# Fused two-layer transformer, eight cores: fp32 first tile, moved weighings, VectorE sums, order of scores and look-ahead products

## The chip, the cores and the metric

One Trainium2 chip, all 8 NeuronCores in two dies of four. Every core runs the same program. The metric is the device time of the slowest core, in microseconds, lower is better.

## The reference, cut to what matters

`x` is [2, 2048, 512] fp32, `cond` is [2, 512]. Two layers follow each other.

```python
# layer 0: modulation from the condition, attention in windows of 128, 8 heads of 64
ada = silu(context) @ W_ada + b_ada                # shift, scale, gate, twice
x = rmsnorm(group_x) * scale1 * (1 + sc_msa) + sh_msa
q, k, v = split(x @ W_qkv + b_qkv)                 # per window; rope on q and k
attn = softmax(q @ k.T / 8); o = attn @ v          # per window and head
x = res + g_msa * (o @ W_out + b_out)
h = gelu(modulated_rmsnorm(x) @ W_ff1 + b_ff1) @ W_ff2 + b_ff2
x = x + g_mlp * h
# layer 1: full attention over 2048 tokens, 16 heads of 32
h = gamma * layernorm(x) + beta                    # gamma, beta from the condition
att = softmax(q @ k.T) / sqrt(512)
h1 = (att @ v) @ Wp.T + bp + x
out = gamma * layernorm(h1) + beta + h1
```

## The kernel before, in words

Each core takes one batch element, rotated so that its own 512 rows come first, computes layer 0 and the keys and values of layer 1 for all 2048 tokens, and the full attention of layer 1 for its 512 rows. There are five phases, one function each: window_attention (to about 310 us), feed_forward, project_qkv (to 808), full_attention (808 to 1012) and output. Every phase has one program for each engine, and each engine runs the phases in turn. Waits are written by hand with semaphores. Precise products are made as a triple of fp32r products (L72 to L74): operand and weights are each split in a rounded part and a remainder, hi and lo. ScalarE rounds the weights (round_hi, L139), VectorE subtracts (rest_lo, L144). The remainder lies where the raw weights lay.

**Start of the window stage.** SP issues the loads in order: tiles 0 and 1, the two modulation parts that are needed at once (shift and scale, in halves), the q weights, the bias rows, the k weights, cos and sin, the v weights, a further modulation part and the output weights. VectorE weighs the two urgent parts with silu(cond), TensorE sums them, and the results are columns in `cols` (L493 to L496). Behind that, ScalarE rounds the q weights and scales tile 0 into `hf` (affine, L394), VectorE and GpSimd each make half of the q weights' remainder (first_rest, L266), VectorE splits tile 0 into hh and hl (split_rows, L557 and L559), and TensorE projects.

**Steps of the window stage.** The stage is a pipeline of 20 steps over 16 tiles: in step s tile s is normalised and turned, tile s-1 is projected to q, k and v (project, 12 products each) and rotated (L605 to L615), tile s-2 has its scores (L711), maxima (L585), exponentials (L424), scaling (L599), transposes (L724) and value products (L745), and tile s-3 its output projection. TensorE goes in this order: transposes of rotated q and k (L697), q product, scores, k product, v product, transposes of the probabilities, turn of the next tile (L685), output projection, value products, a job. Scores wait for the attention remainder `ol` (L567), which VectorE makes first in its step.
The other six modulation parts are weighed by VectorE over the condition (weigh, L549 and L550: one product and three multiply-adds of 128x512), one at the end of each of steps 1 to 6 (WEIGH_AT). Eight jobs (JOB_AT) sum them on TensorE at the end of steps 2 to 9, and VectorE finishes them (finish_job).

**Full attention.** Four items (groups of 4 heads) with 16 key tiles each. For a tile, TensorE makes 4 scores (L1677) in a ring of 3 PSUM banks, and ScalarE 4 exponentials (L1611) into a ring of 4 probability tiles. In the first three items the value products (L1698, 8 records a tile) are made for two tiles at a time behind score 1 of every even tile (PAIR_AT); in the last item for each tile. Between the scores lie look-ahead products (L1117), which make the maxima of later items: VectorE reduces each (L1136), in a ring of 3 banks. PER_TILE holds how many a tile has; one stands before score 1, one before score 2, the rest before score 3:

```python
PER_TILE = ([3, 3, 3, 4] * 4 + [3, 3, 1, 1, 1] + [3] * 11 + [3, 3, 1, 1, 1] + [3, 4, 3, 4, 4, 4, 3, 3, 1])
```

The row sums of the probabilities come in two ways. For the tiles in PE_SUMS, TensorE multiplies them with a column of constants (L1682, 8 records). The other tiles are added elementwise on GpSimd (L1590, 128x2048) into `acc`, which TensorE sums once at the end. In the last item VectorE adds tiles 2 and 3 (L1648), and TensorE takes that in at tile 10. The last item's sums were on TensorE for tiles 6, 9, 12, 14 and 15. In the last item VectorE also makes the reciprocals (L1621), scaling (L1625) and split (L1634, L1636) of the item before, and TensorE makes one triple of the output projection in each tile from 4 on.

**Output.** The last item's values are scaled, projected, and normalised; four stores.

## Time and profile before

| | us |
|---|---|
| timed runs | 1033.63, 1151.23, 1045.92; median 1045.92 |
| profiled execution | 1031.82 |
| its span on the slowest core | 1030.0 |
| spans of the cores | 1023.7 to 1030.0, mean granted clock 0.995 to 0.998 |
| TensorE busy | 981.3 (95%) |
| VectorE, ScalarE, GpSimd busy | 617.1, 423.3, 325.9 |

The profile shows one execution on its slowest core. Times are counted from the span's start. Of TensorE, matmuls (PE) and weight loads (PEld) have records of their own; a plain fp32 matmul has two. Matmul records overlap, so their pitch is shorter than their duration.

### The profile page before, as it was taken

To read this page: it belongs to the slowest core of one execution; us is meant where nothing else is said; L and a number is where in the kernel's file an instruction comes from. 1 tells how busy PE (TensorE), PEld (TensorE's weight loads), DVE (VectorE), ACT (ScalarE), POOL (GpSimd) and SP (SyncE) were. 2 spreads that over 40 slices of the span, in tenths; PEclk is the share of its full clock that TensorE was granted. 3 is DMA by queue.
4 is the path that set the end of the run, shared out by engine and by line. 5 is a ranking of instruction groups with operands and counts; after the bars stand their busy time and mean duration, and the time that the engine had idled before them with its cause. 6 is when DMAs were issued, how large, how long until landed. Compare 5 with 4: busy or idle time off the path is not lost.

```text
span 1030.0 us, 13392 instructions; the slowest of 8 cores (1023.7 to 1030.0 us)
## 1 busy us (share of the span) xinstructions
PE 981.3 (95%) x5045; PEld 717.7 (70%) x5045; DVE 617.1 (60%) x935; ACT 423.3 (41%) x1003; POOL 325.9 (32%) x217
## 2 busy tenths in 40 slices
PE   2899999999999999999999999999999999999997
PEld 2677787777877887888788788887788644444343
DVE  3787878688764554242424336447889867566604
ACT  2444444555653431221212122244432566666663
POOL 1111110112111132020202202032320499998892
PEclk9999999999999999999999999999999999999998
DMA  8704010412215501100110141187687307010101
GB/s 256 250 23 143 31 63 31 147 46 71 60 62 146 202 11 52 52 21 1 52 62 10 52 133 41 37 143 190 145 167 171 78 1 151 4 41 2 52 1 41
DMA packets 44106, 83.44 MB, mean 81 GB/s; under 512 B 4330, under 2 KB 4798, under 8 KB 43843
## 3 DMA queue, kind: packets, MB, share of 16 engines
q1 hardware_dynamic: 41636, 77.96, 27.7%
q10 hardware_dynamic: 2406, 4.63, 2.1%
q8 instruction: 40, 0.66, 0.3%
q14 instruction: 24, 0.20, 0.1%
HBM read 58.84 MB, written 15.80 MB: 72 GB/s over the span
## 4 chain that ended last, share of the span: by engine, by line
PE 80%; DVE 10%; DMA 4%; ACT 2%; issue 2%; SPq 1%; POOL 0%; DVEq 0%; ACTq 0%
PE psum L72 18%; PE psum L74 18%; PE psum L73 18%; PE psum L1677 6%; PE psum L1117 6%; PE psum L1698 5%; PE psum L1682 2%; DMA win_wqkv_raw<-in_w_qkv 2%; DMA all_kst<-qkv_fl 2%; PE psum L711 2%; PE psum L745 1%; PE psum L697 1%; PE psum L724 1%; ACT win_pr L424 1%; DVE all_mx L1136 1%
## 5 line engine op out<-in xcount | busy, mean ns | idle before, releaser
L1136 DVE TENSOR_REDUCE all_mx<-psum 128x1 f32<-128x512 f32 x256 | 161.6, 683 | 50.8 <-PE psum L1117 50.0
L1590 POOL TENSOR_TENSOR l_acc<-l_acc,l_prob 128x2048 f32<-128x2048 f32 x34 | 158.5, 4660 | 13.5 <-ACT l_prob L1611 9.6
L1611 ACT ACTIVATE l_prob<-psum 128x512 f32<-128x512 f32 x256 | 130.9, 614 | 64.1 <-PE psum L1677 63.7
L912 ACT ACTIVATE ff_g<-psum,l_cols 128x512 f32<-128x512 f32 x64 | 44.0, 689 | 246.7 <-PE psum L74 246.7
L948 DVE CAST ff_gh<-ff_g 128x512 fp32r<-128x512 f32 x64 | 34.8, 544 | 173.3 <-ACT ff_g L912 170.8
L72 PE MATMUL psum<-l_rows_hi,l_w_lo 128*128 128x512 f32 x208 | 82.7, 397 | 1.3 <-DVE l_w_lo L144 1.3
L72 PE MATMUL psum<-win_wqkv_hi,win_hl 128*128 128x512 f32 x192 | 80.9, 421 | 2.7 <-DVE win_hl L559 1.9
L73 PE MATMUL psum<-l_rows_lo,l_w_hi 128*128 128x512 f32 x208 | 81.3, 391 | 0.0
L74 PE MATMUL psum<-l_rows_hi,l_w_hi 128*128 128x512 f32 x208 | 81.3, 391 | 0.0
L73 PE MATMUL psum<-win_wqkv_lo,win_hh 128*128 128x512 f32 x192 | 77.5, 404 | 0.0
L74 PE MATMUL psum<-win_wqkv_hi,win_hh 128*128 128x512 f32 x192 | 77.2, 402 | 0.0
L1117 PE MATMUL psum<-all_kst,all_qst 96*128 96x512 f32 x192 | 74.6, 407 | 1.8 <-DVE all_mx L1136 0.9
L72 PE MATMUL psum<-ff_w_hi,ff_gl 128*128 128x512 f32 x192 | 75.7, 394 | 0.0
L74 PE MATMUL psum<-ff_w_hi,ff_gh 128*128 128x512 f32 x192 | 74.9, 390 | 0.0
L73 PE MATMUL psum<-ff_w_lo,ff_gh 128*128 128x512 f32 x192 | 74.7, 389 | 0.0
L348 POOL TENSOR_TENSOR win_var<-win_ss,all_eps 128x1 f32<-128x1 f32 x20 | 5.8, 288 | 215.6 <-ACT win_sq L381 215.6
L1677 PE MATMUL psum<-all_qst,all_kst 98*128 98x512 f32 x192 | 73.1, 427 | 0.8 <-ACT l_prob L1611 0.8
L424 ACT ACTIVATE win_pr<-psum,win_negmax 128x128 f32<-128x128 f32 x128 | 45.0, 378 | 57.5 <-DVE win_negmax L585 57.5
L1698 PE MATMUL psum<-l_prob,l_v 128*32 128x512 f32 x512 | 62.7, 595 | 0.0
L1677 PEld LDWEIGHTS psum<-all_qst,all_kst 98*128 98x128 f32 x192 | 34.7, 188 | 35.5 <-ACT l_prob L1611 26.5
L904 POOL TENSOR_TENSOR ff_xo<-ff_xo,ff_xres 128x512 f32<-128x512 f32 x16 | 20.7, 1322 | 100.2 <-DVE ff_xo L999 100.2
L893 POOL TENSOR_TENSOR ff_var<-ff_ss,all_eps 128x1 f32<-128x1 f32 x12 | 5.5, 462 | 143.5 <-ACT ff_xn L933 143.5
(227 smaller groups left out, 2127.4 us busy)
## 6 DMA issues: line engine op xcount, KB each, us to landing
ff_w_raw<-in_w_ff SPq DMA_DIRECT2D x5, 1024.0 KB, 17.2
win_xres<-in_x SPq DMA_DIRECT2D x16, 256.0 KB, 2.9
x<-win_xo SPq DMA_DIRECT2D x16, 256.0 KB, 2.0
ff_xw<-x SPq DMA_DIRECT2D x16, 256.0 KB, 2.6
ff_xres<-x SPq DMA_DIRECT2D x16, 256.0 KB, 4.6
x<-ff_xo SPq DMA_DIRECT2D x16, 256.0 KB, 2.0
qkv_xw<-x SPq DMA_DIRECT2D x16, 256.0 KB, 6.0
all_kst<-qkv_fh SPq DMA_DIRECT2D x16, 256.0 KB, 7.6
```

The lines of the kernel that those rows point to most:

```text
L72: pe.matmul(out, lhs[1], rhs[0], start=start, stop=False)
L73: pe.matmul(out, lhs[0], rhs[1], start=False, stop=False)
L74: return pe.matmul(out, lhs[0], rhs[0], start=False, stop=stop)
L424: e = act.activation(pr[:, h], score(h), ACT.Exp, bias=negmax[:, 4 * (h % 2) + h // 2:4 * (h % 2) + h // 2 + 1], accum_out=sums[:, h:h + 1])
L912: act.activation(g[:, c_ % 2], ps_f[c_ % 2], ACT.Gelu_apprx_tanh, bias=cols[:, COL["b_ff1"] + c_:COL["b_ff1"] + c_ + 1]).then_inc(gelu_don ...
L948: dve.tensor_copy(gh[:, p], g[:, p]).then_inc(gh_done, 1)
L1117: pe.matmul(self.bank(at), qst[0:96, h, t * P:(t + 1) * P], kst[0:96, h, block * D:(block + 1) * D], start=True, stop=True).then_inc(self. ...
L1136: dve.tensor_reduce(self.mx[:, p, col:col + 1], self.bank(at), AX.X, ALU.max).then_inc(self.done, 1)
L1590: pool.tensor_tensor(a, first, prob[:, kt % RING], ALU.add).then_inc(pool_done, 1)
L1611: act.activation(prob[:, kt % RING, h], ps_st[:, count(item, U, HG * kt + h) % BANKS, :], ACT.Exp).then_inc(exp_done, 1)
L1677: pe.matmul(ps_st[:, n % BANKS, :], kst[item % 3][:, h, kt * P:(kt + 1) * P], qst[item % 3][:, h, :], start=True, stop=True).then_inc(scor ...
L1698: mm = pe.matmul(ps_o[HD * h:HD * h + HD, :], v[kt // 8][:, item, kt % 8, HD * h:HD * h + HD], prob[:, kt % RING, h, :], start=kt == 0, st ...
```

## The change

1. The first token tile isn't split any more. ScalarE scales it into `hf_first` (in the space of `xo`), and TensorE projects it with plain fp32 products of the raw weights (project_first), which need only the loaded chunk. The weights are split behind it on VectorE; first_rest goes. The k weights are loaded ahead of the bias rows, and the loads of tiles 2 and 3 move from ScalarE's queue to SP's, behind the v weights. The turn of tile 1 follows the first tile's q product. Rounding and remainder of the output weights move from step 1 to step 2.
2. The weighings move from the ends of steps 1 to 6 into steps 2 to 7, behind the row maxima.
3. In tiles with value products of the pair, scores 2 and 3 follow directly behind those, and the look-ahead products come behind both.
4. In the last item, VectorE adds tiles 0 to 13, TensorE sums tiles 14 and 15 and VectorE's sum, and GpSimd adds none. The pass over VectorE's sum stands behind the last scores.

```diff
@@ -197,6 +197,7 @@
         xo = m.sb("xo", [P, 2, D])
+        hf_first = xo[:, 0].rearrange("p (c t) -> p c t", c=C)
         psum = common.psum
@@ -228,7 +229,7 @@
         part_loaded = [s(f"part_loaded{n}") for n in range(6)]
-        weighed, job_mm, made, half_lo = s("weighed"), s("job_mm"), s("made"), s("half_lo")
+        weighed, job_mm, made = s("weighed"), s("job_mm"), s("made")
@@ -236,7 +237,7 @@
         PARTS = [G0, SH1, SC1, G1, GAMMA, BETA]
-        WEIGH_AT = {1 + i: i for i in range(len(PARTS))}
+        WEIGH_AT = {2 + i: i for i in range(len(PARTS))}
         JOBS = [(G0, "row"), (SH1, "col"), (SC1, "col"), (G1, "row"), (GAMMA, "col"), (BETA, "col"), (GAMMA, "row"), (BETA, "row")]
@@ -258,12 +259,6 @@
         AT0 = {w: t for t, w in enumerate(ORDER)}
-
-        def first_rest(eng, chunks, sem):
-
-            eng.wait_ge(weights.hi_done, 1)
-            c = wqkv[0]
-            eng.tensor_tensor(c.lo[:, chunks], c.raw[:, chunks], c.hi[:, chunks].bitcast(F32), ALU.subtract).then_inc(sem, 1)
@@ -299,11 +294,14 @@
             weights.load(sp, 0)
+            weights.load(sp, 1)
             sp.dma_start(bqkv[:].rearrange("p a b -> p (a b)"), dram["b_qkv0"].partition_broadcast(P)).then_inc(const_loaded, 16)
-            weights.load(sp, 1)
             sp.dma_start(cos[:], dram["cos"]).then_inc(const_loaded, 16)
             weights.load(sp, 2)
+            for t in range(FIRST):
+                sp.wait_ge(xn_done, t + 1)
+                sp.dma_start(xw[:, t], dram["x"][(t + FIRST) * P:(t + FIRST + 1) * P, :]).then_inc(x_loaded[t], 16)
             sp.dma_start(staged[0][:], part_source(G0)).then_inc(part_loaded[0], 16)
@@ -361,7 +359,6 @@
                 spread(t)
-            first_rest(pool, slice(0, C // 2), half_lo)
             for s_ in range(STEPS):
@@ -383,15 +380,15 @@
 
-                wait(act, hl_done, t)
+                wait(act, hl_done, t - 1)
                 if w0 == 0:
-                    weights.round_hi(act, 0)
                     act.wait_ge(urgent_done, 3)
                 scale, shift = (SCALE0, SHIFT0) if w0 < N else (SCALE1, SHIFT1)
+                to = hf_first if w0 == 0 else hf
                 for c in range(C):
-                    a = act.activation(hf[:, c], ps_x[:, c * P:(c + 1) * P], ACT.Identity,
+                    a = act.activation(to[:, c], ps_x[:, c * P:(c + 1) * P], ACT.Identity,
                                        scale=column(cols, scale, c), bias=column(cols, shift, c))
@@ -437,14 +434,12 @@
             for t in range(FIRST):
-                act.wait_ge(xn_done, t + 1)
-                act.dma_start(xw[:, t], dram["x"][(t + FIRST) * P:(t + FIRST + 1) * P, :]).then_inc(x_loaded[t], 16)
-            for t in range(FIRST):
                 affine(t, t)
-                weights.round_hi(act, t + 1)
+                weights.round_hi(act, t)
+            weights.round_hi(act, 2)
             for s_ in range(STEPS):
                 step(s_)
-                if s_ == 1:
+                if s_ == 2:
                     weights.round_hi(act, 3)
@@ -494,8 +489,6 @@
             dve.scalar_tensor_tensor(made_col(SCALE0), made_col(SCALE0), 1.0, col("scale1"), ALU.add, ALU.mult).then_inc(urgent_done, 1)
-
-            first_rest(dve, slice(C // 2, C), weights.lo_done)
@@ -555,7 +548,7 @@
                 dve.tensor_copy(to_h, hf[:]).then_inc(hh_done, 1)
-                wait(dve, hh_done, t + 1)
+                wait(dve, hh_done, t)
                 dve.tensor_tensor(to_l, hf[:], to_h.bitcast(F32), ALU.subtract).then_inc(hl_done, 1)
@@ -575,7 +568,8 @@
                     if w1 == 0:
-                        weights.rest_lo(dve, 2)
+                        weights.rest_lo(dve, 0)
+                        split_rows(1, 1)
                 for t, w0 in stage0(s_ - 1)[1:]:
@@ -584,6 +578,8 @@
                                       negate=True).then_inc(max_done, 1)
+                if s_ in WEIGH_AT:
+                    weigh(WEIGH_AT[s_])
                 if live(w1, N):
@@ -613,6 +609,9 @@
                     dve.tensor_tensor(qkr[:], qkr[:], rot[:], ALU.add).then_inc(rope_done, 1)
+                    if w1 == 0:
+                        weights.rest_lo(dve, 1)
+                        weights.rest_lo(dve, 2)
                 for t, w0 in stage0(s_)[:1]:
@@ -625,17 +624,11 @@
                     finish_job(JOB_AT[s_])
-                if s_ in WEIGH_AT:
-                    weigh(WEIGH_AT[s_])
-
-            for t in range(FIRST):
-                split_rows(t, t)
-                if t == 0:
-                    weights.rest_lo(dve, 1)
+                if s_ == 2:
+                    weights.rest_lo(dve, 3)
+
             for s_ in range(STEPS):
                 step(s_)
-                if s_ == 1:
-                    weights.rest_lo(dve, 3)
@@ -670,12 +663,19 @@
             def project(w, p, n):
-                if w == 0:
+                if w == 1:
                     weights.wait_split(pe, n)
-                    pe.wait_ge(half_lo, 1)
                 for c in range(C):
                                 c == 0, c == C - 1)
+                mm.then_inc(qkv_mm, 1)
+
+            def project_first(n):
+
+                pe.wait_ge(weights.loaded[n], 16)
+                pe.wait_ge(affine_done, 1)
+                for c in range(C):
+                    mm = pe.matmul(ps_mm[:, n % 2, :], hf_first[:, c, :], wqkv[n].raw[:, c, :], start=c == 0, stop=c == C - 1)
                 mm.then_inc(qkv_mm, 1)
@@ -696,8 +696,11 @@
                         mm.then_inc(qkt_mm, 1)
-                if live(w1, N):
-                    wait(pe, hl_done, AT0[w1] + 1)
+                if w1 == 0:
+                    project_first(0)
+                    turn(1)
+                elif live(w1, N):
+                    wait(pe, hl_done, AT0[w1])
                     wait(pe, qkv_out, 3 * w1)
@@ -710,7 +713,11 @@
                     mm.then_inc(score_mm, 1)
-                if live(w1, N):
+                if w1 == 0:
+                    project_first(1)
+                    pe.wait_ge(qkv_out, 1)
+                    project_first(2)
+                elif live(w1, N):
                     wait(pe, gated_done, w1 - 2)
@@ -752,14 +759,13 @@
             urgent_parts()
-            turn(1)
             for s_ in range(STEPS):
 
-        more = dict(qkv_mm=(qkv_mm, 3 * N), gated=(gated_done, N), prt_out=(prt_out, 2 * N), rows=(hl_done, N + K),
+        more = dict(qkv_mm=(qkv_mm, 3 * N), gated=(gated_done, N), prt_out=(prt_out, 2 * N), rows=(hl_done, N + K - 1),
                     affine=(affine_done, N + K), x1=(x1_done, N), weights=next_weights, sems=m.sems)
@@ -1527,13 +1533,12 @@
 
-    PE_SUMS = [(4, 6, 9, 12, 15)] * END + [(6, 9, 12, 14, 15)]
-    DVE_SUMS = [()] * END + [(2, 3)]
+    PE_SUMS = [(4, 6, 9, 12, 15)] * END + [(KT - 2, KT - 1)]
+    DVE_SUMS = [()] * END + [tuple(range(KT - 2))]
     POOL_SUMS = [[k for k in range(KT) if k not in PE_SUMS[i] + DVE_SUMS[i]] for i in range(ITEMS)]
-    POOL_AT = [sum(len(k) - 1 for k in POOL_SUMS[:i]) for i in range(ITEMS + 1)]
-
-    POOL_END, DVE_END = KT - 1, 10
+    POOL_AT = [sum(max(len(k) - 1, 0) for k in POOL_SUMS[:i]) for i in range(ITEMS + 1)]
+
     DVE_OPS = len(DVE_SUMS[END]) - 1
@@ -1640,12 +1645,12 @@
 
-                    wait(dve, sum_mm, END)
+                    wait(dve, sum_mm, END - 1)
                     first = prob[:, mine[0] % RING]
                     wait(dve, dve_done, dve_after(kt) - 1)
-                    first = acc[:, (END + 1) % 2]
-                dve.tensor_tensor(acc[:, (END + 1) % 2], first, prob[:, kt % RING], ALU.add).then_inc(dve_done, 1)
+                    first = acc[:, END % 2]
+                dve.tensor_tensor(acc[:, END % 2], first, prob[:, kt % RING], ALU.add).then_inc(dve_done, 1)
@@ -1718,20 +1723,21 @@
                         sums(*tiles[m_])
-                if item == END and kt == POOL_END:
-                    wait(pe, pool_done, POOL_AT[ITEMS])
-                    add_sums(acc[:, END % 2], False, False)
-                if item == END and kt == DVE_END:
-                    wait(pe, dve_done, DVE_OPS)
-                    add_sums(acc[:, (END + 1) % 2], False, False)
                 if kt == 2 and item > 0:
                     values(*tiles[m_])
-                looks.tensor(pe, cut[1], cut[2])
-                score(item, kt, 2)
-                looks.tensor(pe, cut[2], cut[3])
-                score(item, kt, 3)
+                if n in PAIR_AT:
+                    score(item, kt, 2)
+                    score(item, kt, 3)
+                    looks.tensor(pe, cut[1], cut[3])
+                else:
+                    looks.tensor(pe, cut[1], cut[2])
+                    score(item, kt, 2)
+                    looks.tensor(pe, cut[2], cut[3])
+                    score(item, kt, 3)
+            wait(pe, dve_done, DVE_OPS)
+            add_sums(acc[:, END % 2], False, False)
             wait(pe, exp_done, count(END, U, U))
```

## Rows read from the trace of the kernel before

**Rows 1.** The page's chain of waits, shares of the span by engine.

```profile
PE 80%; DVE 10%; DMA 4%; ACT 2%; issue 2%; SPq 1%; POOL 0%; DVEq 0%; ACTq 0%
```

**Rows 2.** Timeline of the start: start, duration, engine, line, operation, idle before.

```profile
21.19 0.16 DVE L496 SCALAR_TENSOR_TENSOR l_cols<-l_cols 128x4 f32<-128x4 f32 x1
...
23.00 1.49 ACT L394 ACTIVATE win_hf<-psum,l_cols 128x128 f32<-128x128 f32 x4
...
27.62 0.79 PE L72 MATMUL psum<-win_wqkv_hi,win_hl 128*128 128x512 f32 x1 [1.90 <-DVE win_hl L559]
...
28.55 1.91 ACT L139 ACTIVATE win_wqkv_hi<-win_wqkv_raw 128x2048 fp32r<-128x2048 f32 x1 [4.06 <-DMA win_wqkv_raw<-in_w_qkv]
...
29.91 0.63 PE L74 MATMUL psum<-win_wqkv_hi,win_hh 128*128 128x512 f32 x1
...
32.84 0.50 PE L72 MATMUL psum<-win_wqkv_hi,win_hl 128*128 128x512 f32 x1
...
41.71 1.10 PE L697 MATMUL psum<-all_ident,win_qkr 128*128 128x128 f32 x8 [1.92 <-DVE win_qkr L615]
...
56.69 1.12 PE L666 MATMUL psum<-l_w_raw_hi,win_ones 128*128 128x512 f32 x2
```

**Rows 3.** Waits of TensorE from 41 to 300 us: total, times, longest.

```profile
PE psum L711 <- DVE win_ol L567: 4.8, 5, 1.8
```

**Rows 4.** Timeline of one step of the window stage.

```profile
78.09 2.33 DVE L550 SCALAR_TENSOR_TENSOR l_w_raw_hi<-l_w_raw_hi,win_silu 128x512 f32<-128x512 f32 x3
...
85.36 0.69 DVE L589 TENSOR_TENSOR win_qk<-psum,win_bqkv 128x512 f32<-128x512 f32 x1 [1.78 <-PE psum L74]
...
87.38 0.69 DVE L599 TENSOR_TENSOR win_pr<-win_pr,win_rsum 128x512 f32<-128x512 f32 x1
...
87.98 1.03 PE L724 MATMUL psum<-all_ident,win_pr 128*128 128x128 f32 x8
```

**Rows 5.** Timeline of pairs of tiles in the full attention.

```profile
814.93 0.50 PE L1117 MATMUL psum<-l_kst,all_qst 96*128 96x512 f32 x1
...
818.77 1.92 PE L1698 MATMUL psum<-l_prob,l_v 128*32 128x512 f32 x16
...
824.44 1.07 PE L1682 MATMUL psum<-l_prob,all_scale 128*32 128x512 f32 x8
...
852.51 0.51 PE L1117 MATMUL psum<-l_kst,all_qst 96*128 96x512 f32 x1
...
853.05 4.28 DVE L1136 TENSOR_REDUCE all_mx<-psum 128x1 f32<-128x512 f32 x7 [2.72 <-PE psum L1117]
...
854.99 0.19 PEld L1117 LDWEIGHTS psum<-l_kst,all_qst 96*128 96x128 f32 x1 [0.27 <-DVE all_mx L1136]
...
866.43 0.40 PE L1117 MATMUL psum<-l_kst,all_qst 96*128 96x512 f32 x1
...
866.87 0.69 DVE L1136 TENSOR_REDUCE all_mx<-psum 128x1 f32<-128x512 f32 x1 [1.05 <-PE psum L1117]
```

**Rows 6.** Timeline of the full attention's last item.

```profile
953.97 6.56 DVE L144 TENSOR_TENSOR l_wp_lo<-l_wp_raw,l_wp_hi 128x2048 fp32r<-128x2048 f32 x1
...
966.18 3.38 DVE L1621 RECIPROCAL psum<-psum 128x256 f32<-128x256 f32 x2 [5.66 <-PE psum L1682]
...
971.23 2.29 DVE L1648 TENSOR_TENSOR l_acc<-l_prob 128x2048 f32<-128x2048 f32 x1 [0.94 <-ACT l_prob L1611]
...
975.24 0.96 PE L1677 MATMUL psum<-all_qst,all_kst 98*128 98x512 f32 x3
...
978.08 0.96 PE L1677 MATMUL psum<-all_qst,all_kst 98*128 98x512 f32 x3
...
981.74 0.96 PE L1677 MATMUL psum<-all_qst,all_kst 98*128 98x512 f32 x3
...
1006.36 1.06 PE L1682 MATMUL psum<-l_prob,all_scale 128*32 128x512 f32 x8
...
1007.69 1.06 PE L1682 MATMUL psum<-l_acc,all_scale 128*32 128x512 f32 x8 [0.27 <-POOL l_acc L1590]
```

## The prediction

> **What bounds the kernel now.** I read the page's chain of waits first, then the timeline of the stretches that the change touches, then the waits of TensorE in the window stage. The chain goes through TensorE for 80% of the span, through VectorE for 10% and DMAs for 4% [rows 1]. So an edit pays where it takes TensorE's own work or a wait of TensorE away. The profiled execution took 1031.82 us (span 1030.0 and 1.8 around it). The three timed runs were 1033.63, 1045.92 and 1151.23; their median is 14 us above the profiled one, so I work from the profiled one and keep that scatter in the upper end of the range.
>
> **Part 1, the first token tile in plain fp32.** Before [rows 2]: the modulation columns are ready at 21.35 (21.19 + 0.16), but ScalarE rounds the first weights until 23.1, scales the tile in 1.49 (23.00), VectorE splits it, and the first product starts at 27.62. From there the projections of tile 0 and the rotation bring the transposes of q and k to 41.71. After: ScalarE scales at 21.4, done at 22.9, and the product needs only that and the raw weights (landed by 21.2, when rounding began). It starts 4.7 us sooner.
> The products get dearer. A plain fp32 product of 128x512 is two records, 1.12 together at the high clock, of which some 0.2 is a tail the next overlaps: I take 0.9, against 3 x 0.24 = 0.72 for the split triple (15 products with two switches of 0.34 fill 3.84) [rows 2, 5]. Twelve of them are 10.8 at 2.4 GHz and 21.6 at 1.2 GHz. Before, the engine ran at the low level from 27.62 (six products start within 2.29, 0.46 each) and had the high one at 32.84 (0.50 for a record, 0.63 at 29.91), 5 us after its start. With the same delay the clock rises at 28: 5 us at the low level do 2.8 of the first four, the rest takes 1.1, q is ready at 29.0. The transposes of tile 1 take 0.6, k is ready at 33.2, v at 36.8. Then come v's bias (0.2 for the release and 0.6) and the last rotation (1.2): 38.9 against 41.71, **-2.8 us**.
> What hides the rest: the second weight chunk landed at 28.55, 768 KB of bias rows lay ahead of it and now lie behind, so it is there before 29; the bias rows are needed by VectorE at 29 and gate TensorE only at 33. VectorE has one split (2.29 for 128x2048, as the add of that size [rows 6]) and tile 1's split beside k's product, done at 33.1, and its two other splits behind the rotation, done near 43.5, when TensorE is still in tile 1's q product and scores. The loads of token tiles 2 and 3 move from ScalarE's queue behind the third chunk on SP's; SP's wait for the normalised tiles (13.4) is over by the time it reaches it, and the tiles are squared only after 40.
> Bounds: the low level through all of q and the transposes costs 1.4 more (-1.4). On the other side, tile 1's q product runs at the low level before as well, after 1.9 us without work ahead of 41.71; if the clock survives that gap now, 1.6 more is won (-4.4).
> The Trainium skill (TensorE: Matmul & The Clock Gate, section Part 1: The HAM clock gate) says that the array starts throttled and that sustained activity releases it. By it a denser and earlier start brings the release forward, and the trace agrees on the step (0.63 to 0.40 per record); what it says against this edit is that the dearer fp32 work now falls into the throttled time, which is the upper bound above.
>
> **Part 2, weighing of the modulation parts inside the step.** A weighing is one product of 0.5 and three multiply-adds of 2.33, 2.8 us of VectorE [rows 4]. At the step's end it delays the attention remainder, for which the scores wait: 4.8 us in five steps, the longest 1.8 (the first of them) [rows 3]. It moves behind the row maxima, where VectorE waits 1.78 for k (until 85.36). It overhangs by 1.0. From there VectorE is a chain without gaps to the second scaled half of the probabilities (starts 87.38, ends 88.07), which TensorE needs at 88.5, half a microsecond into its transposes at 87.98. So 1.0 of delay stalls TensorE by 0.5 in each of the five steps with weighings 1 to 5, and by the whole 1.0 in the first, where the rotation itself is the last to end: 3.5 added. Removed: four of the five waits, 3.0, and of the first only 0.5, as the split of the output weights (2.29) takes the old weighing's (2.8) place: 3.5. **Net 0**, between -3 (slack that I don't see hides all overhang) and +3 (the waits for the remainder stay).
>
> **Part 3, two scores directly behind the value products.** The look-ahead products write three banks, so the n-th waits for the reduction of the one three before. A reduction starts 0.44 after its product (866.43, 866.87), or 0.54 where that one is the first behind the value products (852.51, 853.05); it takes 0.69, and seven follow each other at 0.60. Released near 854.95, the sixth product's weights load at 854.99, and the product itself starts 0.1 later: 0.14 in all [rows 5]. Before, with seven look-aheads in a pair of tiles, the first is at 0 and its reduction at 0.54; the sixth can start at 0.54 + 2 x 0.60 + 0.69 + 0.14 = 2.57 and four products and a switch of 0.34 later the next value products start, 3.87 by the sum, 3.84 in the rows (814.93 to 818.77). After, the scores go at 0 and 0.34, the first look-ahead at 0.58, its reduction at 1.02, the sixth at 3.05, the end at 4.35: +0.5. With six look-aheads no such wait decides: before 3.82 (818.77 to 824.44 is 5.67, less 1.85 for the value products, 1.92 with their tail), of which 0.2 is waiting for ScalarE's exponentials; after, ScalarE starts 0.34 sooner and only the fourth look-ahead waits (until 1.85, nominally 1.78): 3.72, -0.1. By the kernel's list of look-aheads per tile there are 6 pairs with seven, 1 with eight, 10 with six and 6 with fewer. The first seven cost 4 x 0.5 and, where TensorE loses 0.2 already, 3 x 0.3; the ten give 1.0, one of the others 0.3. **+1.6 us**. Bounds: -3 (a pair has at most 0.1 to 0.2 of waits, 17 pairs) and +9.9 (the first look-ahead's 0.58 is paid in full in 17 pairs).
>
> **Part 4, the last item's sums.** A pass of column sums makes a tile of 2.84 (975.24 to 978.08) one of 3.66 (to 981.74) [rows 6]: 0.82. Three tile passes (6, 9, 12) and the pass over VectorE's old partial sum inside the loop go: 3.3. The pass over GpSimd's sum goes too, with the wait for it: tile 14's pass starts at 1006.36, the next only at 1007.69, 1.3 later, and it takes 0.9 itself; without it the values start 1.3 sooner. The new pass over VectorE's sum lies after the last scores, in a wait of 0.9 for the last exponentials. **-4.6 us**.
> Cover: VectorE now adds 13 times 2.29 (971.23), 29.8 us, beside reciprocals (3.38), a scaling and two splits of 128x512 (some 0.7 each, as in rows 4): 35.4 from 965.1, so not before 1000.5, and not before tile 13's exponentials (999.5) plus 2.3, 1001.8. TensorE asks near 1005.3. Until tile 5 VectorE lags; its add 4 ends at 979.9, the buffer is wanted for tile 8 at 983. If the adds end late, each microsecond counts in full.
> The first row of that group shows what could break this: a split of the same size took 6.56, with GpSimd busy (an add of 4.6 after the other). The Trainium skill (SBUF — State Buffer, section SBUF: two separate sides) says that a VectorE instruction with two SBUF inputs and a GpSimd one that reads SBUF lock each other out of a shared pair of ports, for the whole instruction. Here GpSimd ends at 965.0 and has no add left in the last item. At 6.56 each the thirteen would be 85 us, and the kernel some 50 us later; this is what the small chance of slower by over 2% stands for.
>
> **Sum.** -2.8 + 0 + 1.6 - 4.6 = -5.8: 1031.8 - 5.8 = **1026.0 us**.
>
> **Rivals.**
> A. The reductions behind the late look-aheads take the whole gain. Place: every pair with look-aheads in the first three items. For: the third reduction is already what the sixth product waits for. Against: six look-aheads leave 0.2 of slack. It decides once these too wait for the third reduction: 17 x 0.58 = 9.9 in place of 1.6, 1031.8 - 7.4 + 9.9 = 1034.3, slower than before.
> B. The clock stays up across the gap before tile 1's transposes (-1.6), the overhang of the weighings is hidden (-3), and scores sent early remove what TensorE waits in a pair (-3 in place of +1.6): 1026.0 - 9.2 = 1016.8. For: each is one wait with little under it. Against: a gap of the same length was followed by the low level before, and three bounds would have to meet.
> C. VectorE is late at the end: if its adds run 2.29 but start only behind the reciprocals and splits (972.4), they end at 1002.2, still in time; it takes 3.1 us more. With adds at 2.8, a sixth tile's lag reaches the ring and the end: 4 to 5 us given back, 1031.
> D. The fp32 tile brings nothing, as tile 1 waits for weights split late (last split at 43.5, its v product near 47): needs 3.5 us more than rows give; 1029.
>
> **How the numbers follow.** Forecast (1022 to 1030) 0.55, A 0.13, B 0.14, C 0.06, D 0.07, a time above 1036 from scatter between runs alone 0.05. The range: down to 1016 takes B in; up it takes C, D, A and the 10 us or so by which a plain run stood over the profiled one: 1016 to 1042. Over 2% (20.6 us, about what a measurement of this kernel can tell from no change) faster needs more than B: 0.03; slower by as much only VectorE's contended adds could make: 0.02; within 2%: 0.95.
>
> **What would show it.** Right: the first projection product near 22.9, transposes of q and k near 38.9; no wait of the window scores for the remainder after their first step, but one of the probability transposes of some 0.5; value-to-value periods longer by 0.5 in pairs with seven look-aheads; thirteen adds on VectorE at 2.3 in the last item, periods of 2.84 there, no wait before the pass over their sum. Wrong: adds above 2.8; a period of pairs with six look-aheads longer by 0.3 or more; the first rotation later than 40.5.

## The result, and the profile after

The changed kernel took 1026.87 us (median), the kernel before 1031.05, measured side by side: ratio 0.995, 95% interval 0.9932 to 0.9968. It is faster by 4 to 5 us, which is within 2%. The forecast was 1026.0. Executions in which a whole die ran at a lower granted clock are left out of every comparison below.

To see where the time went I read the same four milestones on all eight cores of every profiled execution and took their means: the first transposes of the rotated q and k, the first value product of the full attention, the copy-out of item 2's output on ScalarE, and the first reciprocal of the output phase.

| mean of 8 cores, us | first q, k transposes | first value product | attention up to the copy-out | from there to the reciprocal |
|---|---|---|---|---|
| before | 40.46 | 810.86 | 148.55 | 51.63 |
| after | 36.84 | 807.82 | 150.71 | 46.91 |
| difference | -3.62 | -3.04 | +2.16 | -4.72 |

Up to that reciprocal the total is -5.6. It is not the kernel's gain: the output phase behind it took 16.3 us before and 17.3 after (means of eight cores), so the mean span went from 1027.3 to 1022.7, -4.6, and the slowest core's from 1030.0 to 1025.7. The output phase ends with four products. Core 0 after, and core 0 before:

```profile
1018.59 3.78 PE L1915 MATMUL psum<-out_shift,out_ones 1*128 1x512 f32 x4 [1.17 <-DVE out_ln L1860]
```

```profile
1020.62 1.98 PE L1909 MATMUL psum<-out_shift,out_ones 1*128 1x512 f32 x4 [1.19 <-DVE out_ln L1854]
```

Behind one and the same wait the four products run at the high level of the clock (1.98) or at the low one (3.78), or change in between; on core 0 after, the granted clock from 1018 to 1022 is 0.50. They took more than 3.4 on seven of the eight cores after, and on one before.

The page's chain of waits still goes through TensorE, by engine, to be read against [rows 1]:

```profile
PE 82%; DVE 9%; DMA 4%; issue 2%; ACT 2%; SPq 1%; DVEq 0%; ACTq 0%
```

**The start.** The timeline of core 0 after, to be read against [rows 2]:

```profile
19.94 0.16 DVE L491 SCALAR_TENSOR_TENSOR l_cols<-l_cols 128x4 f32<-128x4 f32 x1
20.20 1.50 ACT L391 ACTIVATE win_xo<-psum,l_cols 128x128 f32<-128x128 f32 x4 [11.39 <-DVE l_cols L491]
...
21.84 6.74 PE L678 MATMUL psum<-win_wqkv_raw,win_xo 128*128 128x512 f32 x8 [2.21 <-ACT win_xo L391]
...
28.86 7.03 PE L678 MATMUL psum<-win_wqkv_raw,win_xo 128*128 128x512 f32 x16
...
37.81 1.58 PE L697 MATMUL psum<-all_ident,win_qkr 128*128 128x128 f32 x8 [1.92 <-DVE win_qkr L611]
...
39.62 0.63 PE L73 MATMUL psum<-win_wqkv_lo,win_hh 128*128 128x512 f32 x1
...
41.72 0.40 PE L72 MATMUL psum<-win_wqkv_hi,win_hl 128*128 128x512 f32 x1
```

The product starts 1.7 us behind the end of the columns (20.10); before it was 6.3. Four fp32 products (8 records) fill 6.74, the next eight (16 records) 7.03: 0.84 and 0.44 a record, so q is made at TensorE's low level and k and v at its high one. After the wait of 1.92 the clock falls again on this core, and the transposes and half of tile 1's q product run at the low level: records of 0.63, from 41.72 on 0.40. The windows of that core show the fall in the granted clock (the column behind POOL):

```profile
19.00:28.40 9.40, 7.19 (x11) 3.25 (x12) 0.40 (x3) 3.30 (x5) 0.00 (x0) 1.00 0.93 282
28.40:37.80 9.40, 7.49 (x21) 3.29 (x19) 8.84 (x11) 5.10 (x6) 0.00 (x0) 1.00 0.99 259
37.80:41.70 3.90, 3.89 (x14) 3.36 (x15) 3.90 (x2) 1.80 (x4) 0.99 (x1) 0.56 0.96 298
```

The first window reads 1.00 although its records take twice the time of the second's. So the column can't be trusted there, and I go by the records' durations.

The fall behind the wait is not the same on all cores. On core 3, behind the same wait of 1.92, the records are short at once:

```profile
36.05 1.09 PE L697 MATMUL psum<-all_ident,win_qkr 128*128 128x128 f32 x8 [1.92 <-DVE win_qkr L611]
...
37.21 0.39 PE L73 MATMUL psum<-win_wqkv_lo,win_hh 128*128 128x512 f32 x1
```

From the first q, k transposes to the end of tile 1's q product it takes 5.5 us where the clock falls and 3.9 where it stays. In this execution it fell on six cores of eight; in that of the kernel before, on four.

**The window stage.** The waits of TensorE from 38 to 300, core 0 (total, times, longest), against [rows 3]:

```profile
PE psum L731 <- DVE win_pr L595: 3.2, 9, 1.0
PE psum L697 <- DVE win_qkr L611: 2.5, 2, 1.9
PE psum L714 <- DVE win_ol L560: 1.3, 1, 1.3
```

The scores' waits for the attention remainder went from 4.8 in five steps to 1.3 in one; in their place the transposes of the probabilities wait (3.2 in nine). One step with a weighing, against [rows 4]:

```profile
98.61 0.48 DVE L542 TENSOR_SCALAR l_w_raw<-l_w_raw,win_silu 128x512 f32<-128x512 f32 x1
...
99.12 2.33 DVE L543 SCALAR_TENSOR_TENSOR l_w_raw<-l_w_raw,win_silu 128x512 f32<-128x512 f32 x3
...
101.37 0.68 DVE L585 TENSOR_TENSOR win_qk<-psum,win_bqkv 128x512 f32<-128x512 f32 x1
...
103.31 0.42 PEld L731 LDWEIGHTS psum<-all_ident,win_pr 128*128 128x128 f32 x4 [0.51 <-DVE win_pr L595]
...
104.13 0.66 PE L731 MATMUL psum<-all_ident,win_pr 128*128 128x128 f32 x4 [0.16 <-DVE win_pr L595]
```

k's bias starts without a wait (1.78 before), the scaling is late, and the transposes are cut in two halves that each wait. The turns of tiles 3 to 7 follow each other at 17.33, 17.40, 17.39, 17.46 and 17.39 (core 3), later ones at 16.72: a weighing costs 0.67 a step. Before, the five took 17.01, 17.08, 17.28, 18.31 and 17.47.

**The full attention.** A pair of tiles with seven look-ahead products and the next, with six, on core 0, against [rows 5]:

```profile
825.38 0.72 PE L1682 MATMUL psum<-all_qst,all_kst 98*128 98x512 f32 x2
...
827.71 0.19 PEld L1123 LDWEIGHTS psum<-l_kst,all_qst 96*128 96x128 f32 x1 [0.30 <-DVE all_mx L1142]
...
828.31 0.19 PEld L1123 LDWEIGHTS psum<-l_kst,all_qst 96*128 96x128 f32 x1 [0.41 <-DVE all_mx L1142]
...
829.69 1.06 PE L1687 MATMUL psum<-l_prob,all_scale 128*32 128x512 f32 x8
...
832.40 0.73 PE L1682 MATMUL psum<-all_qst,all_kst 98*128 98x512 f32 x2
...
836.17 1.07 PE L1687 MATMUL psum<-l_prob,all_scale 128*32 128x512 f32 x8
```

From the end of one block of value products to the next block is 829.69 - 825.38 = 4.31 in the pair with seven (3.84 before), 836.17 - 832.40 = 3.77 in the pair with six. The look-aheads' weights wait for maxima (0.30, 0.41) in the pair with seven: there VectorE's reductions set the pace.

**The last item**, against [rows 6]:

```profile
977.62 19.06 DVE L1653 TENSOR_TENSOR l_acc<-l_acc,l_prob 128x2048 f32<-128x2048 f32 x8
...
1000.06 2.29 DVE L1653 TENSOR_TENSOR l_acc<-l_acc,l_prob 128x2048 f32<-128x2048 f32 x1 [0.70 <-ACT l_prob L1616]
...
1005.25 0.73 PE L1682 MATMUL psum<-all_qst,all_kst 98*128 98x512 f32 x2
...
1005.91 1.07 PE L1687 MATMUL psum<-l_acc,all_scale 128*32 128x512 f32 x8
```

Each of the 13 adds takes 2.29 (8 of them, back to back, fill 19.06). The last is done at 1002.35, its pass over the sum starts at 1005.91, and nothing is waited for: 3.5 us of cover.

### The profile page after: what moved, and what is told of

The parts are those of the page before. It is cut to its first block, busy times and chain, and to the rows that moved or that the text cites. A ratio compares the mean times of both kernels' runs of the same rounds, so it can differ in the third digit from the quotient of the medians.

```text
span 1025.7 us, 13313 instructions; the slowest of 8 cores (1017.7 to 1025.7 us)
## 1 busy us (share of the span) xinstructions
PE 983.4 (96%) x5001; PEld 713.8 (70%) x5001; DVE 641.0 (62%) x945; ACT 425.7 (42%) x1003; POOL 284.3 (28%) x208
## 4 chain that ended last, share of the span: by engine, by line
PE 82%; DVE 9%; DMA 4%; issue 2%; ACT 2%; SPq 1%; DVEq 0%; ACTq 0%
PE psum L72 18%; PE psum L74 17%; PE psum L73 17%; PE psum L1682 6%; PE psum L1123 6%; PE psum L1703 6%; PE psum L1687 2%; DVE all_mx L1142 2%; DMA all_kst<-qkv_fl 2%; PE psum L714 2%; PE psum L752 1%; PE psum L697 1%; PE psum L678 1%; DMA l_rows_raw<-in_w_ada 1%; PE psum L731 1%
## 5 line engine op out<-in xcount | busy, mean ns | idle before, releaser
L1616 ACT ACTIVATE l_prob<-psum 128x512 f32<-128x512 f32 x256 | 133.2, 606 | 59.9 <-PE psum L1682 59.6
L1595 POOL TENSOR_TENSOR l_acc<-l_acc,l_prob 128x2048 f32<-128x2048 f32 x27 | 126.4, 4681 | 8.2 <-ACT l_prob L1616 4.8
L72 PE MATMUL psum<-win_wqkv_hi,win_hl 128*128 128x512 f32 x180 | 74.7, 415 | 0.0
L74 PE MATMUL psum<-win_wqkv_hi,win_hh 128*128 128x512 f32 x180 | 71.7, 398 | 0.0
L73 PE MATMUL psum<-win_wqkv_lo,win_hh 128*128 128x512 f32 x180 | 71.7, 398 | 0.0
L1682 PEld LDWEIGHTS psum<-all_qst,all_kst 98*128 98x128 f32 x192 | 33.7, 188 | 35.8 <-ACT l_prob L1616 21.8
L72 PE MATMUL psum<-l_rows_hi,ff_w_lo 128*128 128x512 f32 x128 | 50.0, 391 | 0.0
L74 PE MATMUL psum<-l_rows_hi,ff_w_hi 128*128 128x512 f32 x128 | 49.9, 390 | 0.0
```

The costliest lines, as they stand in the source:

```text
L72: pe.matmul(out, lhs[1], rhs[0], start=start, stop=False)
L73: pe.matmul(out, lhs[0], rhs[1], start=False, stop=False)
L74: return pe.matmul(out, lhs[0], rhs[0], start=False, stop=stop)
L1595: pool.tensor_tensor(a, first, prob[:, kt % RING], ALU.add).then_inc(pool_done, 1)
L1616: act.activation(prob[:, kt % RING, h], ps_st[:, count(item, U, HG * kt + h) % BANKS, :], ACT.Exp).then_inc(exp_done, 1)
L1682: pe.matmul(ps_st[:, n % BANKS, :], kst[item % 3][:, h, kt * P:(kt + 1) * P], qst[item % 3][:, h, :], start=True, stop=True).then_inc(scor ...
```

## The experiments

Each ran against the kernel before on the same chip. "Attention" and "end" are the last two columns of the first table, again as means of eight cores.

**1. The old order of scores and look-aheads.** The changed kernel with part 3 undone:

```diff
-                if n in PAIR_AT:
-                    score(item, kt, 2)
-                    score(item, kt, 3)
-                    looks.tensor(pe, cut[1], cut[3])
-                else:
-                    looks.tensor(pe, cut[1], cut[2])
-                    score(item, kt, 2)
-                    looks.tensor(pe, cut[2], cut[3])
-                    score(item, kt, 3)
+                looks.tensor(pe, cut[1], cut[2])
+                score(item, kt, 2)
+                looks.tensor(pe, cut[2], cut[3])
+                score(item, kt, 3)
```

> The changed kernel with the order of scores and look-ahead products as before. Theory (the reductions behind the late look-aheads cost 0.5 us in each pair with seven of them): the stretch from the first value products to the copy-out of the third item, mean over eight cores 148.6 us before and 150.7 after, goes back to 148.5 to 148.7, pairs with seven look-aheads last 3.85 again instead of 4.31 between their value products, and the kernel takes 2 us less than the changed one, 0.993 of before. Rival (scores first feed ScalarE earlier and the longer stretch has another cause, as one of the states of the clock): the stretch stays near 150.7 and the time doesn't fall.

Measured: 1022.11, ratio 0.9917 (0.9902 to 0.9932). Attention 148.74, 2.0 less than with part 3, end 46.91. Part 3 is a loss. The two ratios are 3.4 us apart; 2.0 of it, 2.6 on cores at one clock, lies in the stage that the edit touches.

**2. The weighings spread.** The changed kernel with each weighing in three pieces in VectorE's gaps:

```diff
                 if s_ in WEIGH_AT:
-                    weigh(WEIGH_AT[s_])
+                    weigh(WEIGH_AT[s_], range(2, C))
...
                                       ALU.subtract).then_inc(ol_done, 1)
+                if s_ in WEIGH_AT:
+                    weigh(WEIGH_AT[s_], range(1, 2))
...
                     weights.rest_lo(dve, 3)
+                if s_ + 1 in WEIGH_AT:
+                    weigh(WEIGH_AT[s_ + 1], range(0, 1))
```

> The changed kernel with each weighing's four instructions spread over VectorE's three idle places of a step: one at the step's end, one behind the attention remainder, two behind the row maxima. Theory (the overhang of 1.0 us behind the maxima stalls the transposes of the probabilities): steps with a weighing fall from 17.4 us to 16.8 each, the first stretch to tile 2's turn by 0.7, in all 3.5 to 4 us of the 117.4 from the first transposes to tile 8's turn; kernel 0.992 of before. Rival (VectorE has no free time in these places; the weighings cost 0.6 wherever they are): 17.3 or more per step and no change of the time.

Measured: 1022.6, ratio 0.9922 (0.9907 to 0.9936). From the first q, k transposes to the first value product 766.55, against 770.98 in the changed kernel's own execution and 770.11 in the mean of the seven executions with its window stage. One step of it on core 0:

```profile
91.17 1.23 DVE L583 TENSOR_REDUCE win_negmax<-psum 128x8 f32<-128x1024 f32 x1 [0.41 <-PE psum L720]
92.31 1.53 DVE L544 SCALAR_TENSOR_TENSOR l_w_raw<-l_w_raw,win_silu 128x512 f32<-128x512 f32 x2
...
94.16 0.69 DVE L589 TENSOR_TENSOR win_qk<-psum,win_bqkv 128x512 f32<-128x512 f32 x1 [0.32 <-PE psum L74]
...
96.77 1.03 PE L737 MATMUL psum<-all_ident,win_pr 128*128 128x128 f32 x8
```

Only two multiply-adds (1.53) stand behind the maxima, VectorE is early for k again (it waits 0.32) and the transposes go in one piece, without a wait. So the stall was the overhang of a whole weighing, and the pieces fit into VectorE's gaps. Not all of the difference is theirs: behind the wait of 1.92 the clock fell on none of the cores here, on six in the changed kernel's execution, which is 1.2 of the 4.4 (6/8 of 1.6). Against run 9, where it fell on no core either and the window stage is the changed kernel's (769.67), the pieces win 3.1.

**3. Part 1 alone**, on the kernel before (weighings, sums and order as before).

> The kernel before with the fp32 first tile alone (with its loads and late splits), weighings at the steps' ends. Theory: first transposes of q and k at 36.8 us as in the changed kernel (40.5 before, means of eight cores), and the gain stays: kernel 0.9965 of before, 3.6 us. Rival (the dearer product work and the late splits give it back at tile 1): tile 2's turn is less than 2 us earlier than before.

Measured: 1033.39, ratio 1.0027 (1.0018 to 1.0037): slower, and my theory missed. The first q, k transposes came at 36.19, 4.3 us sooner, but the turn of tile 8 at 158.87, 1.9 later. The waits of TensorE from 38 to 300 and the timeline around the longest, core 0:

```profile
PE psum L714 <- DVE win_ol L560: 8.0, 5, 5.1
```

```profile
57.22 3.35 DVE L144 TENSOR_TENSOR win_wout_lo<-win_wout_raw,win_wout_hi 128x2048 fp32r<-128x2048 f32 x1
60.49 0.68 DVE L560 TENSOR_TENSOR win_ol<-psum,win_oh 128x512 fp32r<-128x512 f32 x1
...
61.32 1.95 PE L714 MATMUL psum<-win_qkt 64*128 64x128 f32 x16 [5.11 <-DVE win_ol L560]
```

The remainder stands behind three things on VectorE: a job's end, a weighing at the step's end (2.8), and the output weights' split that part 1 moved there (3.35 here, as a GpSimd add of 1.53 lies beside it; 2.29 in the changed kernel). TensorE waits 5.1 us, and the clock falls on top (0.69 granted from 60 to 64). So in this kernel part 2 makes room for part 1. Part 2 without part 1 was not run.

**4. Part 4 alone**, on the kernel before.

> The kernel before with the last item's sums on VectorE alone. Theory: from the third item's copy-out to the first reciprocal of the output phase 46.9 us instead of 51.6, 4.7 less, kernel 0.9955 of before. Rival (that stretch is shorter in the changed kernel because of what lies ahead of it): less than 3 us.

Measured: 1027.37, ratio 0.9961 (0.9947 to 0.9975). Attention 148.56, end 46.89: the last item is 4.7 us shorter with this part alone. The kernel wins 4.0, and the output phase took 17.1, 0.8 more than in the kernel before. That holds beyond this pair: the four executions without part 4 have output phases of 16.3 to 16.8, eight with it 17.0 to 17.5, as the four last products meet the low level on more cores. Only run 9, with GpSimd kept busy, has part 4 and 16.8. Why part 4 brings this is not shown.

**5 and 6. Part 3 alone**, on the kernel before, twice.

> The kernel before with the new order of scores and look-ahead products alone. Theory: the stretch from the first value products to the third item's copy-out grows from 148.6 to 150.7 us, kernel 1.002 of before. Rival (it hurts only together with the other parts): no growth.

> Kernel before with part 3 of the change alone (two scores directly behind the value products), timed again. Theory: attention 150.3 to 150.7 in place of 148.5, nothing else moved: ratio 1.002 (1.001 to 1.003). Rival: the loss is there in the profile alone, ratio 1.0.

The first has no execution that can be compared with the kernel before. The second: 1032.75, ratio 1.0018 (1.0006 to 1.003), attention 150.68, end 51.64. The loss is real and about 2 us.

**7. One score first.** The changed kernel with score 2 ahead of the look-aheads and score 3 between them, in every pair:

```diff
                 if n in PAIR_AT:
                     score(item, kt, 2)
-                    score(item, kt, 3)
-                    looks.tensor(pe, cut[1], cut[3])
+                    looks.tensor(pe, cut[1], cut[2])
+                    score(item, kt, 3)
+                    looks.tensor(pe, cut[2], cut[3])
```

> The changed kernel with one score, then a look-ahead, then the other score and the other look-aheads behind the value products. Theory (what counts is how late the first look-ahead starts: 0 before, 0.58 in the changed kernel, 0.34 here): pairs with seven look-aheads last 3.85 + 0.24 = 4.1 us between their value products, the whole stretch 149.5 to 149.9. Rival (the two scores ahead must stand together to do harm or good): 3.85 or 4.31.

One execution that can be compared, 1021.99 us; attention 148.01, where I had expected 149.5 to 149.9. Block to block on core 0, in us, beside the others (by look-aheads in the pair; the pair with three is the one right behind those with seven and eight; its value before is 4.34 on core 2, as the clock fell there on core 0):

| | before | after | one score first |
|---|---|---|---|
| seven, first four pairs | 3.85 to 3.90 | 4.31 to 4.36 | 4.07 to 4.15 |
| seven, last two | 4.01, 4.03 | 4.30, 4.31 | 4.07 |
| eight | 4.49 | 4.95 | 4.73 |
| three | 4.46 | 4.80 | 4.58 |
| six, ten pairs | 3.80 to 3.88 | 3.71 to 3.87 | 3.57 to 3.67 |

A score ahead costs 0.23 in the first four pairs with seven, the length of one score (two: 0.46), as the theory had it. That it wins 0.2 in pairs with six I had not foreseen; that is why the attention is shorter than expected.

**8. Even look-aheads.** The changed kernel with no pair above six in the first item; the products moved to tiles 20 and 36 and the last pairs:

```diff
-    PER_TILE = ([3, 3, 3, 4] * 4 + [3, 3, 1, 1, 1] + [3] * 11 + [3, 3, 1, 1, 1] + [3, 4, 3, 4, 4, 4, 3, 3, 1])
+    PER_TILE = ([3, 3, 3, 3] * 4 + [3, 3, 1, 1, 3] + [3] * 11 + [3, 3, 1, 1, 3] + [3, 4, 3, 4, 3, 4, 3, 4, 1])
```

> The changed kernel with the look-ahead products of tiles 3, 7, 11 and 15 moved to tiles 20 and 36, and one of tile 41 to tile 44, so that the first item has no pair with seven. Theory: pairs with seven are 0.54 longer than those with six though one product is 0.24; the first item gains 4 x 0.54 = 2.2, the pairs that get two more give back 2 x 2 x 0.24 = 1.0 to 1.5: the stretch falls by 0.7 to 1.2 from 150.7. Rival (only the sum of the work counts): it stays at 150.7.

One execution, 1027.24 us; attention 152.66, where I had expected 149.5 to 150.0: missed. Most of the 2 us is the clock's, not the edit's: core 0, where it stayed high, has 150.52, against 150.33 on such cores of the changed kernel. On five cores it fell at the end of item 2 (152.2), on two also near 868 (154.8). At one clock the edit costs 0.2 in place of winning 0.7 to 1.2: on core 0 the first four pairs with seven fell from 4.33 to 3.7, but those with tiles 20 and 36 rose from 3.6 to 5.04, and the last pair, which got one more, from 4.80 to 5.40. In tiles 20 and 36 VectorE scales and splits the output of the item before:

```profile
865.07 0.75 DVE L1641 SCALAR_TENSOR_TENSOR l_o_lo<-psum,all_bvs,l_o_hi 128x512 fp32r<-128x512 f32 x1
865.74 2.48 DVE L1142 TENSOR_REDUCE all_mx<-psum 128x1 f32<-128x512 f32 x4
...
866.48 0.50 PE L1123 MATMUL psum<-l_kst,all_qst 96*128 96x512 f32 x1 [1.08 <-DVE all_mx L1142]
```

The single look-aheads in those tiles leave room for that work. This supports the mechanism of part 3: a look-ahead costs what VectorE's reduction is late.

**9. GpSimd kept busy in the last item.** The changed kernel with eight dummy subtractions on GpSimd, each waiting for the one before:

```diff
+                if item == END and kt % 2 == 0:
+                    wait(pool, sum_mm, END)
+                    pool.tensor_tensor(acc[:, (END + 1) % 2], acc[:, (END + 1) % 2], acc[:, (END + 1) % 2], ALU.subtract).then_inc(pool_extra, 1)
+                    wait(pool, pool_extra, kt // 2 + 1)
```

> The changed kernel, with eight subtractions of a 128x2048 buffer from itself added on GpSimd in the last item; nothing reads or waits for their result, and the outputs are the same. Theory of the shared ports (VectorE's adds and GpSimd's instructions shut each other out): an add takes up to 6.5 us where one of GpSimd's (4.6) is in the way, and the kernel is 8 x 2 to 8 x 4.6 less 3.5 of slack, 12 to 33 us, slower. Rival (the slow add near 954 us had another cause): adds stay at 2.3 us and the time is that of the changed kernel.

One execution: 1039.83; attention 151.17, end 63.16, 16.3 longer. Core 0:

```profile
963.15 43.86 POOL L1589 TENSOR_TENSOR l_acc<-l_acc 128x2048 f32<-128x2048 f32 x8 [4.23 <-PE psum L1692]
...
981.23 5.50 DVE L1658 TENSOR_TENSOR l_acc<-l_acc,l_prob 128x2048 f32<-128x2048 f32 x1
...
984.66 5.53 POOL L1589 TENSOR_TENSOR l_acc<-l_acc 128x2048 f32<-128x2048 f32 x1
...
986.85 2.06 ACT L1621 ACTIVATE l_prob<-psum 128x512 f32<-128x512 f32 x4 [3.54 <-DVE l_acc L1658]
...
1011.66 2.29 DVE L1658 TENSOR_TENSOR l_acc<-l_acc,l_prob 128x2048 f32<-128x2048 f32 x1
```

GpSimd is busy almost without a pause from 963.2 to 1007.0, and eight of VectorE's thirteen adds lie beside it. The first three of these take 4.02, 3.29 and 4.24; the next five fall into step with GpSimd and take 5.50 each, in place of 2.29, and ScalarE waits 3.54 for the buffers. The very first add and the last four, behind GpSimd's end, take 2.29. Part 4 lives on GpSimd being idle.

**10. Parts 1 and 2 together**, on the kernel before.

> Kernel before with parts 1 and 2 of the change alone (plain fp32 first tile, weighings behind the row maxima). Theory: part 1 alone was slower since its VectorE work in the third step then lay ahead of the attention remainder; with part 2 the stall of 5 us is gone. First q and k transposes 3.5 us sooner than before (36.9), the turn of tile 8 some 2.8 sooner (154.2), attention 148.5, end 51.6; ratio 0.9973, 0.996 to 0.9985. Rival: the gain of the window stage in the changed kernel comes from where the clock rose in that execution, not from the edits: ratio 1.0.

Measured: 1026.33, ratio 0.9961 (0.995 to 0.9973): a gain of 4.0. First q, k transposes 35.86, first value product 805.66, attention 148.56, end 51.64. With run 3 (ratios 0.0066 apart) this shows that part 2 is worth 7 us once part 1 is there. Some of it is that the clock fell behind the wait of 1.92 on one core here and on four in run 3.

**11. An order for each kind of pair.** Old order where a pair has seven or eight look-aheads (and in the one with three), one score first elsewhere:

```diff
-                if n in PAIR_AT:
+                if n in PAIR_AT and n not in (2, 6, 10, 14, 38, 40, 42, 44):
                     score(item, kt, 2)
-                    score(item, kt, 3)
-                    looks.tensor(pe, cut[1], cut[3])
+                    looks.tensor(pe, cut[1], cut[2])
+                    score(item, kt, 3)
+                    looks.tensor(pe, cut[2], cut[3])
```

> Changed kernel with the order by pair alone: old order (look-aheads, score, look-aheads, score) in the pairs with seven or eight look-ahead products and in the one with three behind them, one score first in the others. Theory: a score ahead of the look-aheads costs only where the third reduction before is what the sixth product waits for, and gains where there are six or fewer. So value block to value block 3.85 in pairs with seven (4.32 in the changed kernel) and 3.57 with six (3.72), attention 146.4 in place of 150.7, kernel 4.3 us under the changed one: ratio 0.991. Rival: the two orders can't be had together, as the rings of probabilities and scores are as full at the start of a pair of six as the pair of seven leaves them: 3.8 in pairs with six, attention 148.0 to 148.7, ratio 0.9925 to 0.993.

Measured: 1021.84, ratio 0.9912 (0.9897 to 0.9927), attention 146.08. Core 2, a pair with seven and the next:

```profile
810.90 1.92 PE L1703 MATMUL psum<-l_prob,l_v 128*32 128x512 f32 x16
...
812.75 0.50 PE L1682 MATMUL psum<-all_qst,all_kst 98*128 98x512 f32 x1
...
816.32 1.06 PE L1687 MATMUL psum<-l_prob,all_scale 128*32 128x512 f32 x8
```

816.32 - 812.75 = 3.57 with six, and the pair with seven before it took 3.86. The two orders can be had together. Over the old order everywhere (run 1) the stage wins 2.0 at one clock (145.7 against 147.7) and the mean span 1.8, but the kernel's time hardly moves: 1021.84 against 1022.11, with overlapping intervals, as its slowest core took 1019.8 us in both profiled executions.

**12. All of it.** Run 11's order, run 2's weighings, and tile 14 of the last item added on VectorE too (one pass of column sums less):

```diff
-    PE_SUMS = [(4, 6, 9, 12, 15)] * END + [(KT - 2, KT - 1)]
-    DVE_SUMS = [()] * END + [tuple(range(KT - 2))]
+    PE_SUMS = [(4, 6, 9, 12, 15)] * END + [(KT - 1,)]
+    DVE_SUMS = [()] * END + [tuple(range(KT - 1))]
```

> Changed kernel with three things altered. (1) Order by pair: in the eight pairs with seven or more look-ahead products, and the one with three that follows the eight, the old order (look-aheads, score, look-aheads, score); in the other pairs one score, look-aheads, the other score, look-aheads. (2) The weighings cut into three pieces in gaps of VectorE, as in the run with the weighings spread. (3) Tile 14 of the last item is added on VectorE too, so that TensorE has one pass of column sums less there. Theory: the three are independent, so attention 146.4 from first value product to item 2's copy-out (150.7 in the changed kernel), window stage 4.4 shorter, the end 0.5 shorter than 46.9; together 1017 to 1019, ratio to the kernel before 0.987 (0.985 to 0.990). Rival: the gains of order in the pairs with six look-aheads are taken by the exponentials of ScalarE (attention 148 then), ratio 0.989 to 0.991.

Measured: 1018.26, ratio 0.987 (0.9851 to 0.9888), 12.7 us under the kernel before and 3.6 under run 11. Attention 146.26; from the first q, k transposes to the first value product 767.38, 2.7 less than the seven executions that have the changed kernel's window stage (770.11 in the mean), where I had expected 4.4. The expected value came from run 2, where the clock fell on no core behind the wait of 1.92; here it fell on four, which is the 0.8 between 767.38 and run 2's 766.55. The end is 0.56 shorter.

## Why the prediction was right

The sum said -5.8. The stages that it covers gave -5.6 in the two profiled executions, but the mean span gave -4.6, the slowest core -4.3 and the ratio about 5, because the sum has no term for the output phase. The time itself, 1026.0 against 1026.87, is closer than the sum deserves: it starts from 1031.8, 0.8 above the median of the kernel before, and two of its terms are off in opposite directions. Term by term:

| term | predicted | measured |
|---|---|---|
| part 1, up to the first q, k transposes | -2.8 | -3.6 |
| part 2, from there to the full attention | 0 | +0.6 in this pair, about 0 over all |
| part 3, order of scores | +1.6 | +2.2, on cores alike +2.5 |
| part 4, last item's sums | -4.6 | -4.7 |
| output phase, no term in the sum | 0 | +1.0 |

**Part 1** was sized too low. The growth of the product work was right: from first product to transposes 14.1 became 16.0 on the cores that I read. The error is the term "starts 4.7 us sooner": over eight cores the first product went from 26.97 to 21.34, 5.6 sooner. I had read one core, whose product came 6.3 behind the end of the columns; the mean was 7.0, and now it is 1.7. The remaining 0.3 is chance, as the columns themselves came sooner in this execution. Over all executions (three with the old start, ten with the new) the transposes moved from 39.79 to 36.03, so the pair of the first table is not above the average. On core 0 the clock rose at 28.0, where I had put it, but by two errors that cancel: the product began 1.1 us sooner than foreseen, and the rise came 6.2 behind it and not 5. On the other cores it came 2.9 to 6.2 behind.
Rival B's first leg, that the clock survives the gap before tile 1's transposes, came on two of the eight cores. I had argued against it that a gap of the same length was followed by the low level before. That is true of the one core that I had read; on cores 0, 2, 3 and 6 before, the records behind the gap are 0.39. Over the thirteen executions compared here it fell on 32 cores of 104, at 1.6 us each (5.5 against 3.9). What decides it is not shown.
The Trainium skill (TensorE: Matmul & The Clock Gate, section Part 1: The HAM clock gate) says that the array starts throttled and that activity releases it. The trace agrees on the first rise: with the product 5.8 us sooner (core 0 after, core 1 before) it came at 28.0 in place of 32.4.

**Part 2** came out at the value, by terms that were each off. The stall was placed right but is 0.67 a step, not 0.5: the second half of the transposes waits too. Over the five steps and the tail of tile 1 the differences cancel: from the first q, k transposes to the first value product it was 770.16 over three executions with the old weighings and 770.11 over seven with the new. The changed kernel's own execution had 770.98, the one before 770.40. Of these +0.6, 0.4 is the fall of the clock behind the wait of 1.92 on six cores in place of four, which varies as much between executions of one window stage (none to six cores of eight). What I missed is that the terms are not independent: without part 2, part 1 costs 3 us (run 3) instead of gaining. I had costed part 1's late split as the successor of the removed weighing, which holds only with part 2 in place.

**Part 3** had the right mechanism, and one count was wrong. Pair by pair on core 0: the first four with seven +0.44 to +0.48 (predicted 0.5), two others with seven and the one with eight +0.27, +0.30 and +0.46 (0.3 each), the ten with six together -0.8 (-1.0). The miss is "one of the others 0.3": the pair with three look-aheads right behind those with seven and eight, which I put among the gains. It lost 0.46 on cores at one clock (4.34 to 4.80), as VectorE is still behind there; core 0 shows 0.35 only because its clock fell there before. These add up to 2.5, which is what cores at one and the same clock show (147.76 before, 150.3 after).
Rival A, that six look-aheads too would wait in full, fell: those pairs gained.

**Part 4** came out as worked out up to the first reciprocal, and rival C (adds late) did not come: 3.5 us of cover. What the sum left out is the output phase, some 0.8 longer in the kernels with part 4 (run 4). The condition behind the chance of slower was real: with GpSimd busy an add takes up to 5.50 (run 9), not far from the 6.56 that I had put on it. That run's end is 16 us longer and not 50, as only eight of its thirteen adds met GpSimd.

Rival D fell: part 1 brings its gain if the remainder is let through. Of the signs: the first product is at 21.8 where 22.9 was foreseen, but the columns were 1.3 sooner on this core, and behind them it came 1.7 and not 1.6; value-to-value, adds and the pass without a wait are as said. The scores' wait after the first step is gone.

Together the parts measured apart give 0.9961, 1.0018 and 0.9961, 6.2 us faster; the interval of the whole change (3.3 to 7.0) holds that.

## What to carry to other kernels

Where two engines alternate in a ring, count for each group how late the slower one's answers are: the same reordering lost 0.46 us in groups of seven and won in groups of six, and an order for each kind made the stage 2.0 us shorter than the old one, where the single new order had made it 2.5 longer. An edit that moves work into a step can turn negative on what stood there already; test it with and without the edit that clears the place. Long work on VectorE (13 adds) is cheap only as long as GpSimd, which slows it down from 2.29 to as much as 5.50 an add, is idle. Work that overhangs a gap by a microsecond can be cut into pieces that fit, as here. And a milestone read on one core can mislead: a fall of the clock behind a short wait costs 1.6 us on some cores and nothing on others, so read all cores, and compare those with the same falls.
